# Moving a layer norm, its logits and its stores into the loop of a recurrence in a two-layer language-model tower

## What was changed

The second norm, its two stores, its turned rows and its logits are done for each batch inside the recurrence, one turn behind the batch's finish (OUTPUT). ScalarE takes the token norm, the second norm, the squared deviation and the affine part of the group norm from VectorE, each as an activation with a scale and a bias; GpSimd makes the biases. The bonus is no longer added by VectorE: TensorE puts twice the bonus into bank 7 ahead of the sixteen terms. The variance is summed by two matmuls instead of an addition on VectorE. The steps at which the parts stand are set anew, v and its sum use banks 5 and 6 instead of bank 0, and the first expert weights and the second group of constants are loaded when the recurrence begins.

```diff
             sp.wait_ge(s_phase, 8)
             sp.dma_start(*WEIGHTS1[0]).then_inc(s_weights1, 16)
-            sp.wait_ge(s_phase, 12)
             for dst, src in WEIGHTS2:
                 sp.dma_start(dst, src).then_inc(s_weights2, 16)
-
-            sp.dma_start(out.rearrange("b (j p) d -> p (b j) d", p=P), h[:, :, :]).then_inc(s_out, 16)
-            rows = y_rows.rearrange("(j p) d -> p j d", p=P)
-            for b in range(B):
-                sp.wait_ge(s_dy, b + 1)
-                sp.dma_start(rows[:, b * TQ:(b + 1) * TQ, :], picked[:, b % 2, :, :]).then_inc(s_ystore[b % 2], 16)
-
-            sp.wait_ge(s_dlc, B)
-            sp.dma_start(prob[:, :], lg[:, :].rearrange("e (c n) -> e c n", c=NC)).then_inc(s_spread, 16)
 
             def load(i):
                 for par in range(2):
@@ -439,10 +436,24 @@
                     sp.dma_start(f2[:, par, :, :], t["f2"][ds(e, 1), :, :].rearrange("e (k p) d -> p (e k) d", p=P))\
                       .then_inc(s_load[par], 16)
 
-            turns(sp, NE // 2, load)
+            load(0)
+            out_tiles = out.rearrange("b (j p) d -> p (b j) d", p=P)
+            rows = y_rows.rearrange("(j p) d -> p j d", p=P)
+            for b in range(B):
+                c = slice(b * TQ, (b + 1) * TQ)
+                sp.wait_ge(s_dy, b + 1)
+                sp.dma_start(rows[:, c, :], picked[:, b % 2, :, :]).then_inc(s_ystore[b % 2], 16)
+                sp.dma_start(out_tiles[:, c, :], h[:, c, :]).then_inc(s_out, 16)
+
+            sp.wait_ge(s_phase, 12)
+            sp.wait_ge(s_dlc, B)
+            sp.dma_start(prob[:, :], lg[:, :].rearrange("e (c n) -> e c n", c=NC)).then_inc(s_spread, 16)
+
+            with sp.Fori(1, NE // 2) as i:
+                load(i)
...
+            def token_shift(b):
+                pool.wait_ge(s_crstd, b + 1)
+                pool.tensor_tensor(y_shift[:, :], neg_mean[:, :], rstd[:, 0:TQ], ALU.mult).then_inc(s_shift, 1)
...
-                    if e == 7 and bg is not None:
+                    if e == 10 and bg is not None:
                         group_rstd(bg)
+                    if e == 15 and bg is not None:
+                        out_rstd(bg)
...
+            def out_rstd(b):
+                c = slice(TQ, 2 * TQ)
+                pool.wait_ge(s_dvar, b + 1)
+                wait(pool, s_dy, b)
+                pool.tensor_tensor(rstd[:, c], var_eps[:, c], half_neg[:, c], ALU.pow).then_inc(s_drstd, 1)
+                pool.wait_ge(s_drstd, b + 1)
+                pool.tensor_tensor(out_shift[:, :], out_neg_mean[:, :], rstd[:, c], ALU.mult).then_inc(s_dshift, 1)
...
+            def normalise_out(b, par):
+                act_e.wait_ge(s_dshift, b + 1)
+                wait(act_e, s_dyt, b - 1)
+                act_e.nop().then_inc(s_apart_act, 1)
+                wait(act_e, s_ystore[par], 16 * (b // 2) if isinstance(b, int) else 8 * (b - par))
+                act_e.nop().then_inc(s_apart_act, 1)
+                for q in range(TQ):
+                    last = nc.scalar.activation(picked[:, par, q, :], row(h, b * TQ + q), ACT.Identity,
+                                                scale=rstd[:, TQ + q:TQ + q + 1], bias=out_shift[:, q:q + 1])
+                last.then_inc(s_dy, 1)
+
+            def turned_out(b, par):
+                act_e.wait_ge(s_dyt, b + 1)
+                wait(act_e, s_dl, b - 1)
+                nc.scalar.activation(pickedT[:, par, :], bank[:, 0, :], ACT.Copy).then_inc(s_dytc, 1)
+
+            def logits_out(b, par):
+                act_e.wait_ge(s_dl, b + 1)
+                act_e.nop().then_inc(s_apart_act, 1)
+                nc.scalar.activation(lg[:, ds(b * T, T)], bank[0:NE, 0, :], ACT.Copy).then_inc(s_dlc, 1)
...
+            def deviation(b):
+                act_e.wait_ge(s_mean, b + 1)
+                nc.scalar.activation(gn_dev[:, :], gn_mv[:, 0:1], ACT.Square, bias=gn_mean[:, :]).then_inc(s_gm, 1)
+
+            def group_affine(b):
+                act_e.wait_ge(s_grstd, b + 1)
+                nc.scalar.activation(gn_gain[:, :], gn_rstd[:, :], ACT.Identity,
+                                     scale=vec1[:, 8:9]).then_inc(s_affine, 1)
+                act_e.wait_ge(s_affine, 3 * b + 1)
+                nc.scalar.activation(gn_off[:, :], gn_gain[:, :], ACT.Identity, scale=gn_mean[:, :],
+                                     bias=vec1[:, 9:10]).then_inc(s_affine, 1)
+                act_e.wait_ge(s_affine, 3 * b + 2)
+                nc.scalar.activation(wkv[:, :], wkv[:, :], ACT.Identity, scale=gn_gain[:, :],
+                                     bias=gn_off[:, :]).then_inc(s_affine, 1)
+
+            def normalise(b, par):
+                act_e.wait_ge(s_shift, b + 1)
+                act_e.nop().then_inc(s_apart_act, 1)
+                for q in range(TQ):
+                    last = nc.scalar.activation(y[:, q, :], row(h, b * TQ + q), ACT.Identity,
+                                                scale=rstd[:, q:q + 1], bias=y_shift[:, q:q + 1])
+                last.then_inc(s_cy, 1)
...
-            READY = {4: neighbours, 8: decay_and_k, 9: decay_of, 11: gate_r, 12: v_high, 13: gate_g}
-            turn(None, 0, 1)
-            turn(0, 1, 0)
-            with act_e.Fori(0, B // 2 - 1) as i:
-                turn(2 * i + 1, 2 * i + 2, 1)
-                turn(2 * i + 2, 2 * i + 3, 0)
-            turn(B - 1, None, 1)
+            FINISH = {9: deviation, 12: group_affine}
+            OUTPUT = {1: normalise_out, 3: turned_out, 6: logits_out}
+            READY = {2: normalise, 4: turned, 5: neighbours, 8: decay_and_k, 9: decay_of, 11: gate_r, 13: v_high, 14: gate_g}
+            turn(None, 0, None, None, 1)
+            turn(0, 1, None, None, 0)
+            turn(1, 2, 0, None, 1)
+            turn(2, 3, 1, 0, 0)
+            with act_e.Fori(1, B // 2 - 1) as i:
+                turn(2 * i + 1, 2 * i + 2, 2 * i, 2 * i - 1, 1)
+                turn(2 * i + 2, 2 * i + 3, 2 * i + 1, 2 * i, 0)
...
                 dve.wait_ge(s_acc, DK * b + DK)
-                ch.link(v.scalar_tensor_tensor(wkv[:, :], bank[:, 7, :], 0.5, bonus[:, par, :], ALU.mult, ALU.add))
+                dve.wait_ge(s_sig, 2 * b + 1)
+                ch.link(v.scalar_tensor_tensor(wkv[:, :], bank[:, 7, :], 0.5, sig_r[:, par, :], ALU.mult, ALU.mult))
                 dve.nop().then_inc(s_wkv, 1)
-                dve.wait_ge(s_sig, 2 * b + 1)
-                ch.link(v.tensor_tensor(wkv[:, :], wkv[:, :], sig_r[:, par, :], ALU.mult))
                 ch.link(v.bn_stats(gn_stat[:, :], wkv[:, :]), apart=s_apart)
                 v.bn_aggr(gn_mv[:, :], gn_stat[:, :]).then_inc(s_gm, 1)
 
             def group_mean(b, par):
                 dve.wait_ge(s_gmr, 2 * b + 1)
-                dve.wait_ge(s_gm, 2 * b + 1)
-                ch.link(v.tensor_scalar(gn_mean[:, :], bank[:, 0, 0:1], 1.0 / DK, None, ALU.mult))
-                ch.link(v.tensor_tensor(gn_dev[:, :], gn_mv[:, 0:1], gn_mean[:, :], ALU.subtract))
-                ch.link(v.tensor_tensor(gn_dev[:, :], gn_dev[:, :], gn_dev[:, :], ALU.mult))
-                v.tensor_tensor(gn_dev[:, :], gn_dev[:, :], gn_mv[:, 1:2], ALU.add).then_inc(s_gm, 1)
+                v.tensor_scalar(gn_mean[:, :], bank[:, 0, 0:1], -1.0 / DK, None, ALU.mult).then_inc(s_mean, 1)
 
             def group_variance(b, par):
                 dve.wait_ge(s_gmr, 2 * b + 2)
                 v.tensor_scalar(gn_var[:, :], bank[:, 0, 2:3], 1.0 / DK, EPS, ALU.mult, ALU.add).then_inc(s_gvar, 1)
 
-            def group_norm(b, par):
-                dve.wait_ge(s_grstd, b + 1)
-                ch.link(v.tensor_tensor(gn_gain[:, :], gn_rstd[:, :], vec1[:, 8:9], ALU.mult))
-                ch.link(v.tensor_tensor(gn_off[:, :], gn_gain[:, :], gn_mean[:, :], ALU.mult))
-                ch.link(v.tensor_tensor(gn_off[:, :], vec1[:, 9:10], gn_off[:, :], ALU.subtract))
+            def gated_output(b, par):
+                dve.wait_ge(s_affine, 3 * b + 3)
                 dve.wait_ge(s_sig, 2 * b + 2)
-                ch.link(v.tensor_scalar(wkv[:, :], wkv[:, :], gn_gain[:, :], gn_off[:, :], ALU.mult, ALU.add))
                 v.tensor_tensor(wkv[:, :], wkv[:, :], sig_g[:, par, :], ALU.mult).then_inc(s_on, 1)
 
             def add_output(b, par):
                 dve.wait_ge(s_co, b + 1)
                 hb = h[:, ds(b * TQ, TQ), :]
                 ch.link(v.tensor_tensor(hb, hb, bank[:, 0, :].rearrange("p (q d) -> p q d", q=TQ), ALU.add))
-                dve.nop().then_inc(s_hadd, 1)
+
+            def out_stats(b, par):
+                wait(dve, s_dshift, b)
+                dve.nop().then_inc(s_apart, 1)
+                for q in range(TQ):
+                    last = v.bn_stats(stats[:, TQ + q, :], row(h, b * TQ + q))
+                ch.link(last, apart=s_apart)
+                for q in range(TQ):
+                    last = v.bn_aggr(mv[:, TQ + q, :], stats[:, TQ + q, :])
+                ch.link(last)
```

(178 more changed lines are left out.)

49 lines of the change are left out of this document (18 added, 31 removed).

## The computation

```python
def step(state, inp):
    rt, kt, vt, wt = inp
    state_contrib = jnp.einsum('bhde,bhe->bhd', state, kt)
    bonus = kt * u[None] * vt.sum(-1, keepdims=True)
    ot = jax.nn.sigmoid(rt) * (state_contrib + bonus)
    new_state = wt[..., None] * state + kt[..., None] * vt[..., None, :]
    return (new_state, ot)
...
wkv = 0.5 * (wkv_fwd + wkv_bwd)
o = wkv.transpose(0, 2, 1, 3)
mean = o.mean(axis=(1, 3), keepdims=True)
var = o.var(axis=(1, 3), keepdims=True)
o = (o - mean) * jax.lax.rsqrt(var + EPS)
o = o * gn_w.reshape(1, 1, H, D) + gn_b.reshape(1, 1, H, D)
out = o.reshape(B, T, C) * g
return out @ Wout.T
...
h = h + _L1_attn_ref(_layernorm(h, axis=-1), ...)
h = h + _L1_ffn_ref(_layernorm(h, axis=-1), ...)
...
logits = x_flat @ Wr
probs = jax.nn.softmax(logits, axis=0)
vals, idx = jax.lax.top_k(probs.T, C)
```

## The kernel as it stood

| | |
|---|---|
| time, median of 3 runs | 1835.42 us (1832.91 to 1836.1) |
| profiled execution | 1832.62 us, span 1830.9 us |
| busy: PE, DVE, ACT, POOL | 74%, 58%, 26%, 40% |
| chain that ended last | PE 34%, DVE 28%, issue 18%, POOL 13%, DMA 3% |
| v_all copies of ScalarE, waiting for TensorE | 214.4 us of 1830.9 |
| both sums of GpSimd, waiting for VectorE's second scan | 101.2 us |

### One profiled run, no edit

How to read it: one execution, slowest core, us unless ns; L and a number is a source line. 1 busy time by engine, 2 the same in 40 slices (tenths; PEclk the granted TensorE clock), 3 DMA queues, 4 the chain that set the end, 5 groups by cost and what they waited for, 6 DMA issues and landing times.

```text
span 1830.9 us, 21706 instructions
## 1 busy us (share of the span) xinstructions
PE 1348.4 (74%) x6074; PEld 841.9 (46%) x6075; DVE 1058.0 (58%) x2029; ACT 476.3 (26%) x764; POOL 740.4 (40%) x691
## 2 busy tenths in 40 slices
PE   2668898989668599996477777787776411798786
PEld 1235455544444499974233443344333111556554
DVE  3866667767353133334369999999999557600000
ACT  0033333444312122221143332333231200032221
POOL 6320000000017633347356655666666100167776
PEclk9588888889759899998788988998899655588987
DMA  1600000000001112211100000000000400023322
GB/s 49 236 1 1 0 0 0 0 0 1 12 0 49 54 53 57 57 47 51 47 0 0 1 1 0 0 0 0 0 0 0 126 0 0 9 46 61 62 48 28
DMA packets 58944, 50.34 MB, mean 27 GB/s; under 512 B 7480, under 2 KB 52315, under 8 KB 58637
## 3 DMA queue, kind: packets, MB, share of 16 engines
q1 hardware_dynamic: 42508, 32.40, 5.8%
q0 software_dynamic: 16384, 17.33, 4.8%
HBM read 29.12 MB, written 22.02 MB: 28 GB/s over the span
## 4 chain that ended last, share of the span: by engine, by line
PE 34%; DVE 28%; issue 18%; POOL 13%; DMA 3%; ACT 1%; DVEq 1%; POOLq 1%; SPq 0%; ACTq 0%
DVE bwd L1176 6%; PE bank L1637 5%; PE bank L1512 5%; PE bank L1550 3%; POOL back L518 3%; PE bank L1657 3%; POOL x_slots L495 3%; POOL out L597 3%; DVE term L1183 3%; DVE fwd L1174 3%; DVE neg_max L922 2%; PE bank L1900 2%; PE bank L1499 2%; PE bank L1537 2%; PE bank L1568 1%
## 5 line engine op out<-in xcount | busy, mean ns | idle before, releaser
L536 POOL TENSOR_TENSOR kv<-k,v_all 128x512 f32<-128x512 f32 x128 | 163.4, 1276 | 94.5 <-ACT v_all L718 85.1
L922 DVE TENSOR_REDUCE neg_max<-bank 128x1 f32<-128x512 f32 x256 | 165.2, 685 | 27.4 <-PE bank L1512 27.1
L547 POOL TENSOR_TENSOR both<-fwd,bwd 128x512 f32<-128x512 f32 x128 | 139.5, 1090 | 101.2 <-DVE bwd L1176 101.2
L1727 PE MATMUL bank<-part,pick 128*128 128x512 f32 x256 | 99.2, 472 | 93.6 <-DVE term L1183 93.6
L648 ACT ACTIVATE probs<-bank 128x1024 f32<-128x1024 f32 x128 | 129.6, 1024 | 146.5 <-PE bank L1537 144.9
L1174 DVE TENSOR_TENSOR_SCAN fwd<-bank,kv 128x512 f32<-128x512 f32 x128 | 155.7, 1217 | 17.1 <-POOL kv L536 12.6
L484 POOL MEMSET all_ones<- 128x128 f32 x1 | 0.2, 205 | 391.0 <-DVEq L363 391.0
L1735 PE MATMUL bank<-term,ident 128*128 128x512 f32 x256 | 152.5, 681 | 1.5 <-DVE term L1183 1.4
L1176 DVE TENSOR_TENSOR_SCAN bwd<-bank,kv 128x512 f32<-128x512 f32 x128 | 153.0, 1195 | 0.0
L1512 PE MATMUL bank<-k_rows,q_rows 64*128 64x512 f32 x256 | 125.2, 545 | 23.9 <-DVE neg_max L922 18.1
L1720 PE MATMUL bank<-part,pick 128*128 128x512 f32 x256 | 129.2, 589 | 14.4 <-ACT v_all L718 14.4
(11 more groups left out here) (295 smaller groups left out, 2605.0 us busy)
## 6 DMA issues: line engine op xcount, KB each, us to landing
x_slots<-act SPq DMA_DIRECT2D x1, 4608.0 KB, 16.1
x_rows<-x_slots SPq DMA_DIRECT2D x18, 256.0 KB, 2.9
e_slots<-e_rows SPq DMA_DIRECT2D x18, 256.0 KB, 2.4
f<-in_f SPq DMA_DIRECT2D x16, 256.0 KB, 3.2
w<-in_w SPq DMA_DIRECT2D x2, 1536.0 KB, 8.8
out<-h SPq DMA_DIRECT2D x1, 2048.0 KB, 8.8
y_rows<-picked SPq DMA_DIRECT2D x8, 256.0 KB, 2.3
sw<-in_sw SPq DMA_DIRECT2D x3, 384.0 KB, 6.4
```

Of the source, the lines that this page charges most:

```text
L536: pool.tensor_tensor(kv[:, e % 2, :], k1[:, par, :], v_all[:, e % 2, :], ALU.mult).then_inc(s_kv, 1)
L547: pool.tensor_tensor(both[:, e % 2, :], fwd[:, e % 2, 0:T], bwd[:, e % 2, 1:T + 1], ALU.add).then_inc(s_both, 1)
L922: v.tensor_reduce(neg_max[:, m // NQ, qt, h4:h4 + 1], bank[:, 2 + m % 2, :], AX, ALU.max, negate=True).then_inc(s_max, 1)
L1727: last = mm(bank[:, 3 + e % 2, :], pick[:, e, :], part1[:, par, lo, :], start=(lo == 0), stop=(lo == 1))
```

## Expected

The prediction took VectorE to set the recurrence's pace: 31 us saved there plus 19 us behind it, less 2 us at the start, made 48 us. It forecast 1787 us, between 1766 and 1810.

## Measured

Run time went down by 2.4%.

The changed kernel takes 1790.26 us (median of 4, 1785.29 to 1791.48) against 1834.16 us of the kernel before timed beside it: a ratio of 0.9755, 95% interval 0.9733 to 0.9777, or 44 us less. The profiled execution took 1785.29 us (span 1783.5 us). The kernel before came out between 1834 and 1838 us in the three sets of runs of this study, so kernels are compared by their ratio to it. Differences of a few microseconds between two traces can therefore be chance.

The account below looks back on a forecast made before the run.

Parts of the forecast that it names:

- What bounds the recurrence: In the recurrence, VectorE sets the pace, busy 56.67 of 60 us, until TensorE or hops between engines take over.
- The gain in the recurrence: Over seven turns, a net 5.6 us a batch, about 39 us, of which 31 us was expected.
- The discount: In the recurrence, only four fifths of 39 us kept, 31 us, because TensorE's added work and waits will show.
- Which operations it comes from: VectorE's savings per batch: token normalisation at least 1.9 us, gating 1.05, deviation 3.1, affine operations 1.2.
- The end: Behind the recurrence, the second norm's 29 us chain shrinks to about 10 us, saving 19 us.
- the statistics: Second norm's statistics, added to VectorE in each batch; with two small negations about 1.6 us.
- The start: Ahead of the recurrence, about 2 us given back because TensorE also waits for the second group of constants.
- The slower rival: In the recurrence, ScalarE held by new waits; each turn loses 7 us, ending near 1870 us; chance of slower 0.05.

## Looking back

### Why the prediction was right

The forecast of 1787 us (1766 to 1810, faster) held: 1790.26 us were measured, 44 us less than before. That the sum came so near is in part luck: in the traces the recurrence gave 6.5 us more than forecast, and the start took 6.3 us more. The main cause is the work that VectorE handed over in the recurrence, the loop over the batches (one batch is a turn of 16 steps). With all of it put back, and the second norm left inside the loop, the kernel took 0.9949 of the time before instead of 0.9755, and the recurrence took 489.0 us instead of 444.1 us. With the work handed over and the norm put back as a stage of its own, it took 0.9737, with an interval of 0.9713 to 0.9762: the moved norm adds nothing that can be measured. The new steps at which the parts of a turn stand were not undone alone.

**What bounds the recurrence: right.** The forecast read from VectorE's 56.67 us busy of 60 that it sets the pace. Between the two kernels its busy time fell by 40.4 us and the stretch by 37.5 us, and in the kernel with everything put back both rose again, by 40.1 and 44.9 us. VectorE idled 25.1 us before and 28.0 us after.

**The gain in the recurrence: right in sign, a fifth too small.** 31 us were forecast (5.6 us a turn, four fifths kept), 37.5 us came in the traces, whose spans differ by 3.5 us more than the medians. The discount, made because TensorE's added matmuls and waits would show, was too large.

**Which operations it comes from: this step failed.** The forecast priced each part at its busy time in the kernel before; over seven turns that is 22 us for the deviation, priced highest, 13 us at least for the token norm, 8 us for the affine part and 7 us for the gate. In the kernel before, VectorE did spend that time, so the sum came out near. But put back alone in the changed kernel, the deviation made VectorE only 7.5 us busier, the token norm 16.1 us and the gate with the bonus 8.1 us. The affine part was not run alone; with everything back it was 40.1 us, which leaves 8.4 us for it. What failed is the use of a busy time as the price of an operation wherever it stands: 1.04 us of a one-column operation was nearly all waiting for GpSimd (0.16 us when GpSimd stood still), and on VectorE at step 7 of the turn instead of step 4 the same three operations took 0.30 us on average. So, by these runs, about two thirds of the deviation's 21.6 us went with its new step, and handing it over was worth the rest at most.

Of the kernel times only the token norm's is clear of noise: with it put back the kernel took 0.9839 of the time before (1808.6 us), about 15 us more than the changed kernel's 0.9755. With the gate and the bonus put back it took 0.9779, and with the deviation 0.9728. The recurrences of the traces were 25.1, 11.0 and 3.2 us longer in these three; since the changed kernel's trace is of its fastest execution, that is likely some microseconds too much.

The Trainium skill, SBUF — State Buffer, section Who interferes with whom, says that VectorE and GpSimd lock each other out only over a pair of ports that they share: a VectorE instruction with two inputs in SBUF contends with a GpSimd instruction that reads SBUF, and one in a two-port mode, which `tensor_scalar` can enter, contends with GpSimd for a whole instruction. The trace agrees for two inputs: three one-column operations with two SBUF inputs ended within 0.02 us of the GpSimd instruction beside them. Four `tensor_scalar` operations of the token norm took 2.49 us beside two GpSimd instructions, 0.34 us each by their median; in which mode these ran no trace here shows.

**The end: right in size, worth nothing on balance.** 29 us of second norm were to shrink to 10 us, a saving of 19 us; from the last scan to the logits' transfer the kernel saved 18.2 us. But the statistics, forecast at 1.6 us a turn and taking that, stay on VectorE: with the norm taken out of the loop the recurrence was 10.8 us shorter and the end 13.0 us longer. That end was shorter than before's: two waits for stores, 9.22 and 3.92 us, had become one of 5.19 us. In the kernel before, the nine transfers of the second group of constants were issued from 1427.53 us on, ahead of the store of h, which so was issued at 1431.50, just before the first normalised rows at 1431.98; in the kernel with the norm as a stage of its own these constants were loaded earlier, and the store of h was issued 4.4 us ahead of the rows. That this is the reason was not tested apart.

**The start: mis-sized, and for another reason.** 2 us were given back for a wait for constants; 8.3 us were lost. Of these 2.0 us lie ahead of the recurrence's own loads. The other 6.3 us are no wait for constants, by the chains of the two kernels (start, duration, what). Before:

```profile
914.61 2.08 PE bank L1763 x2
...
919.85 0.60 ACT part L742
...
930.07 1.22 DVE fwd L1174
```

After:

```profile
917.57 2.07 PE bank L1825 x2
...
924.21 0.60 ACT part L814
...
927.44 1.28 ACT L829
...
928.73 0.61 ACT sig_r L829
...
929.38 1.24 PE bank L1825 x2
930.62 1.71 PE bank L1827 x2
932.33 1.61 PE bank L1825 x2
...
933.96 0.61 ACT sig_g L838
```

The first projection starts 3.0 us later, so 1.0 us came with the token norm, which now goes through GpSimd's product and ScalarE. From there to ScalarE's copy of a projection (`part`) took 1.4 us longer; TensorE's granted clock was 0.56 in that stretch, 0.71 before. The largest part, 4.0 us, lies behind it: v is now projected into the bank that the gate of r is read from, so its projection begins at 929.38, behind ScalarE's sigmoid and the table load before it. In the kernel before TensorE had run these projections by 924.1, with the sigmoid still to come at 924.37. Giving the first batch another bank was not tried.

**The slower rival did not come true, but it is there.** ScalarE, with its waits in order, was to hold the copies of v that every step needs, so that each turn lost 7 us. VectorE's wait for the products behind them rose from 12.6 to 20.8 us in the whole recurrence, about 1 us a turn.

Open: TensorE's granted clock in the recurrence rose from 0.90 to 0.97 with the change. It was 0.94 with the token norm put back and 0.91 with everything put back, but 0.96 in the shortest recurrence, 433.3 us, with the norm as a stage of its own. What it gave by itself was not measured.

### What to carry to other kernels

Before pricing an operation by its busy time, look for the same operation in a stretch where the neighbour engine stands still, and at what ends together with it in the timeline: the difference is waiting, and a step later it may be gone. Where one engine sets the pace, hand over first what runs long beside GpSimd, here the four normalisations a turn that were worth about 15 us of the kernel, and put one part back at a time to see which one paid. A stage pulled into a loop is worth only what it saves at the end less what it leaves on the loop's slowest engine: here 13.0 us against 10.8 us, no difference that these runs can tell.

### What the runs showed of the hardware

- A one-column VectorE operation with two SBUF inputs took 0.99 to 1.04 us on average beside back-to-back GpSimd instructions, 0.16 us without. At a step with one GpSimd instruction in flight three of them took 0.46, 0.29 and 0.16 us on average; with the second column as a scalar operand each took 0.21 us there.
- The output's gate on VectorE took 693 ns at step 8 of the turn in the kernel before and 1218 ns at step 12 in the changed one (8.5 us for the seven in the recurrence instead of 4.9 us): the change gave back 3.6 us this way. With the affine part ahead of it put back on VectorE it took 693 ns at step 12 too, so it is not the step by itself.
- The token norm put back took 14.9 us of VectorE for 24 operations whose median is 0.34 us, so about half of it was not their own work; in the trace VectorE also idled 9.0 us more. By the kernel times the whole was worth about 15 us.
